# Window attention and local neighbour selection on one core: projections and feed-forward on 32-row tiles, shorter DVE sequences, an order written out for each engine, band copies on ACT

## The chip, the cores and the metric

The kernel runs on one core of a Trainium2 chip. Its time is the device time of one execution in microseconds. The median of three runs of the kernel before is 259.1 us (256.58 to 260.89).

## The reference, cut to what matters

The input x has 16 images of 32 channels by 32 x 32 pixels, in float32. Two blocks follow each other, each behind a normalisation of every channel, each with a residual.

```
x = x + attention(_gn(x))            # windows of 16 pixels, 4 heads of 8 channels
x = x + block(_gn(x))                # as the code below shows for one block

k = clip(connection_counts(x), None, 9)          # per pixel, from |x - upsampled(downsampled x)|
sim = einsum('bchw,bcjhw->bjhw', xn, pn)         # cosine with the 9 neighbours (3 x 3)
w = exp(sim_sorted) * (rank < k);  w = w / sum(w)
output = einsum('bcjhw,bjhw->bchw', patches_sorted, w)
enhanced = output + groupnorm(x) * gamma + beta
return enhanced + w2 @ relu(w1 @ enhanced + b1) + b2
```

The counts need the largest and the smallest difference of each image.

## The kernel before, in words

The 16 images are worked in four groups of four; a group lies on 128 partitions (4 images x 32 channels), 1,024 pixels along the free side. In attention a group has four quarters of 16 windows (the second number in calls such as `scores(g, n)`). The work is a software pipeline of three stages: in one turn a group `ga` begins attention, a group `gs` before it ends attention and goes through its similarities, and a group `gf` two before it ends with its weights, the aggregation and the feed-forward. Each engine has its own queue, worked strictly in the order of the program text; a semaphore wait at the head holds all behind it.

Attention: ACT normalises x into `xh` (L740); PE projects K, Q and V (L427, L433, L444); ACT copies K (L746), SP spreads it into `k_slots` by eight transfers a group (L395); V goes through DRAM into `v_slots`. Scores (L456 for the bias, L460) are shifted by their maximum on DVE (L988, L991), put through the exponential on ACT (L774), summed on DVE (L997, L1001), transposed on PE (L473) and copied by ACT (L779); the value step (L487) is normalised on DVE (L1012), turned to channels on PE (L497) and added to x (L1018).

Second block: DVE gets mean and variance (`second_norm`), ACT writes the normalised group into `x2p` (L787), of which there is one copy, padded by a pixel. DVE multiplies `x2p` by itself shifted four ways (L1066); GpSimd and ACT build the upsampled image, and the last GpSimd step subtracts it (L1344). PE sums the products over channels (L514), ACT copies the sums out (L823, L827), DVE takes lower bounds of the squared norms (`ssq`, L1077), a reciprocal root by integer guess and three Newton steps (L309 on), and similarities (L1088, L1092). The counts (L1114 to L1170) find extremes with 32 x 32 transposes on DVE. Comparisons (L1101) and PE matmuls (L530 to L539) give ranks; `weigh` (L1177 to L1189) gives weights. PE transposes them (L558), ACT copies them (L845), PE spreads them into a banded matrix, eight pieces of 512 columns (L573) in two banks by turns: ACT copies the even pieces (L850), DVE the odd (L1195). PE multiplies x2 transposed (L552) by the band (L586, `aggregate`), DVE adds into `enh` (L1200), and two matmul layers follow (L605, ACT's ReLU L856, L613) with the last addition (L1209) and the store. `second_input` of the next group overwrites `x2p`, so it waits for both calls of L1200:

```
            def second_input(g):
                act.wait_ge(s_gn2, GN2 * g + GN2)
                ...
                after(act, s_enh, g, 2, 0)
```

## Time and profile before

| | |
|---|---|
| median of three runs | 259.1 us |
| the profiled execution | 259.77 us |
| its span, first to last instruction | 257.9 us |
| PE busy | 196.8 us (76%), 3308 matmul instructions |
| DVE busy | 195.1 us (76%), 563 instructions |
| ACT busy | 115.1 us (45%), 196 instructions |
| GpSimd busy | 68.2 us (26%), 69 instructions |
| mean granted clock of PE | 0.894 of full speed |

The span is one execution. The 1.9 us between it and its time lie around it. An engine's busy time counts its instructions, not its waits.

### The profile page before, as it was taken

The page shows a single profiled execution, that of the slowest core. Times are in us where ns is not written, and L with a number is a line of the kernel's source. Part 1 is how long each engine was busy: PE and PEld are TensorE (multiplying, and loading weights), DVE is VectorE, ACT ScalarE, POOL GpSimd, SP SyncE. Part 2 cuts the span into 40 slices and gives each one's busy share as a digit, 9 for nine tenths or more (in the row PEclk, how much of TensorE's full clock was granted, in tenths as well). Part 3 has the DMA queues.
Part 4 walks back from the last instruction along what each step waited for, and adds up shares of the span by engine and source line. Part 5 has one row for each costly group of instructions (what it writes and reads, how often), then busy time and mean ns, then how long its engine had stood idle before and what let it go on. Part 6 is the DMA issues. An engine that isn't in the chain of part 4 may idle for free.

```text
span 257.9 us, 7768 instructions
## 1 busy us (share of the span) xinstructions
PE 196.8 (76%) x3308; PEld 141.9 (55%) x3308; DVE 195.1 (76%) x563; ACT 115.1 (45%) x196; POOL 68.2 (26%) x69
## 2 busy tenths in 40 slices
PE   0396699845879997999799799977697854377884
PEld 0144476724656794577568655666676242265731
DVE  2893757699799987999998879899968749853312
ACT  1461356134759542563884255553420453424140
POOL 9998000058300001870000048400000582000000
PEclk9997999965999999999999979999777998555599
DMA  5934205220003212102050220010000002000001
GB/s 152 315 52 135 65 3 81 85 81 3 4 4 51 33 64 58 48 4 86 0 84 0 103 68 3 30 59 0 0 3 5 0 3 81 1 3 0 3 3 81
DMA packets 8291, 11.93 MB, mean 46 GB/s; under 512 B 1600, under 2 KB 5952, under 8 KB 8256
## 3 DMA queue, kind: packets, MB, share of 16 engines
q1 hardware_dynamic: 8016, 11.30, 15.6%
q8 instruction: 26, 0.43, 0.7%
q10 hardware_dynamic: 240, 0.13, 0.2%
q14 instruction: 9, 0.07, 0.1%
HBM read 5.14 MB, written 4.19 MB: 36 GB/s over the span
## 4 chain that ended last, share of the span: by engine, by line
issue 58%; POOL 18%; PE 9%; DVE 7%; POOLq 6%; ACT 1%; DVEq 0%
POOL v_slots L1297 3%; POOL k_slots L1281 3%; POOLq L1330 3%; POOL enh L1344 3%; POOL up_d L1331 2%; POOL x2T L1334 2%; PE bank L586 2%; PE bank L605 2%; POOLq L1343 1%; PE bank L613 1%; PE bank L573 1%; POOLq L1335 1%; POOL tapsel L1302 1%; PE bank L514 1%; POOL enh L1341 1%
## 5 line engine op out<-in xcount | busy, mean ns | idle before, releaser
L1329 POOL TENSOR_TENSOR x2T<-x2p 128x512 f32<-128x512 f32 x4 | 6.5, 1620 | 138.2 <-ACT x2p L787 138.2
L1066 DVE TENSOR_TENSOR planes<-x2p 128x1088 f32<-128x1088 f32 x16 | 26.6, 1719 | 1.4 <-ACT x2p L787 1.4
L552 PE MATMUL bank<-par,x2p 128*102 128x128 f32 x128 | 21.6, 309 | 6.5 <-ACT x2T L840 6.0
L840 ACT ACTIVATE x2T<-bank 102x512 f32<-102x512 f32 x32 | 18.2, 597 | 10.8 <-PE bank L552 10.8
L586 PE MATMUL bank<-planes,x2T 102*32 102x32 f32 x1024 | 16.7, 236 | 7.6 <-issue 5.8
L514 PE MATMUL bank<-planes,par 128*32 128x170 f32 (+1 forms) x512 | 14.7, 270 | 9.8 <-DVE planes L1066 4.5
L552 PEld LDWEIGHTS bank<-par,x2p 128*102 128x102 f32 x128 | 16.3, 148 | 9.8 <-ACT x2T L840 7.9
L427 PE MATMUL bank<-xh,wk_n 128*128 128x512 f32 x16 | 9.7, 737 | 14.0 <-ACT xh L740 14.0
L487 PE MATMUL bank<-v_slots,probsT 128*32 128x128 f32 x512 | 18.1, 285 | 2.9 <-DMA v_slots<-v_mem 2.4
L586 PEld LDWEIGHTS bank<-planes,x2T 102*32 102x32 f32 x1024 | 15.5, 135 | 8.7 <-issue 6.4
L460 PE MATMUL bank<-k_slots,q_half 128*32 128x128 f32 x512 | 19.9, 303 | 0.0
L514 PEld LDWEIGHTS bank<-planes,par 128*32 128x32 f32 x512 | 12.4, 115 | 13.3 <-issue 8.9
L497 PE MATMUL bank<-tokens,attn 128*128 128x64 f32 x128 | 18.3, 288 | 0.4 <-DVE x_all L1018 0.4
L487 PEld LDWEIGHTS bank<-v_slots,probsT 128*32 128x32 f32 x512 | 13.6, 113 | 8.2 <-issue 7.4
L460 PEld LDWEIGHTS bank<-k_slots,q_half 128*32 128x32 f32 x512 | 14.7, 119 | 6.3 <-issue 6.1
L497 PEld LDWEIGHTS bank<-tokens,attn 128*128 128x128 f32 x128 | 16.3, 200 | 2.6 <-issue 2.5
L605 PE MATMUL bank<-enh,par 128*128 128x512 f32 x32 | 17.0, 655 | 0.9 <-ACT x2T L856 0.9
L774 ACT ACTIVATE probs<-probs 128x512 f32<-128x512 f32 x16 | 10.1, 631 | 15.6 <-DVE probs L991 15.2
L1012 DVE SCALAR_TENSOR_TENSOR attn<-bank,masks,precip 128x256 f32<-128x256 f32 x32 | 13.9, 477 | 4.0 <-PE bank L487 3.7
L1195 DVE COPY planes<-bank 102x512 f32<-102x512 f32 x16 | 11.0, 689 | 7.4 <-PE bank L573 7.3
L850 ACT ACTIVATE planes<-bank 102x512 f32<-102x512 f32 x16 | 9.6, 598 | 15.5 <-PE bank L573 15.5
L573 PE MATMUL bank<-wT,tapsel 108*102 108x128 bf16 x128 | 14.5, 258 | 1.7 <-issue 0.9
(157 smaller groups left out, 430.6 us busy)
## 6 DMA issues: line engine op xcount, KB each, us to landing
x_all<-in_x SPq DMA_DIRECT2D x4, 512.0 KB, 4.8
k_slots<-k_sb SPq DMA_DIRECT2D x32, 64.0 KB, 2.3
v_mem<-v_sb SPq DMA_DIRECT2D x4, 512.0 KB, 3.2
v_slots<-v_mem SPq DMA_DIRECT2D x32, 64.0 KB, 2.5
out<-x_all SPq DMA_DIRECT2D x4, 512.0 KB, 3.1
par<-in_par SPq DMA_DIRECT2D x1, 337.0 KB, 5.7
par<-in_par SPq DMA_DIRECT2D x8, 32.2 KB, 4.7
par<-in_par SPq DMA_DIRECT2D x8, 24.3 KB, 3.1
```

What stands on the lines that cost most here:

```text
L460: ins = pe.matmul(s[32 * (w % 4):32 * (w % 4 + 1), (w // 4) * P:(w // 4 + 1) * P], q_half[:, win * 32:(win + 1) * 32], k_v[:, :, win * WIN ...
L487: ins = pe.matmul(ps_o[32 * (w % 4):32 * (w % 4 + 1), (w // 4) * P:(w // 4 + 1) * P], probsT[:, (n % 2) * BANK + w * 32:(n % 2) * BANK + ( ...
L497: ins = pe.matmul(ps_oT[:, j * 64:(j + 1) * 64], attn[:, (n % 2) * BANK + j * P:(n % 2) * BANK + (j + 1) * P], tokens[:, :], start=True, s ...
L514: ins = pe.matmul(ps_z[32 * quad:32 * (quad + 1), at:at + (planes.stop - planes.start) * PW], pc("chansum", r8 * 32, 32), pl_v[:, planes, ...
L552: ins = pe.transpose(ps_xT[b % 2][0:REACH, r4 * P:(r4 + 1) * P], x2p[:, at:at + REACH], ident)
L573: ins = pe.matmul(ps_band[b % 2][0:REACH, x * P:(x + 1) * P], tapsel[0:TAPS, at:at + REACH], wT[0:TAPS, b * P:(b + 1) * P], start=True, st ...
L586: ins = pe.matmul(ps_agg[n][i * C:(i + 1) * C, r * W:(r + 1) * W], x2T[0:REACH, at:at + C], band_v[0:REACH, row // R8, row % R8, i, :], st ...
L605: pe.matmul(ps_hid[u][:, :], pc("w1", u * P, P), enh[:, n * BANK:(n + 1) * BANK], start=True, stop=True).then_inc(s_h, 1)
L840: act.activation(x2T[0:REACH, b * BANK:(b + 1) * BANK], ps_xT[b % 2][0:REACH, :], ACT.Copy) \
L1012: ins = dve.scalar_tensor_tensor(out[:, half], o[:, half], own, r, ALU.mult, ALU.mult)
L1066: dve.tensor_tensor(plane(q), x2p[:, PW:PW + ROWS], x2p[:, PW + shift:PW + shift + ROWS], ALU.mult) \
L1195: dve.tensor_copy(band[0:REACH, b * BANK:(b + 1) * BANK], ps_band[1][0:REACH, :]).then_inc(s_bandD, 1)
```

## The change

**Tiles on PE.** The projections of K and Q and both feed-forward layers were one matmul of 128 rows by 512 columns each. The weights are zero outside four blocks of 32 by 32, one per image. Now each is four matmuls of 32 rows; the second half of the pixels goes to other tiles than the first (its images come out rotated by one block, and K is spread accordingly).

**DVE.** The reciprocal root has eight steps and not eleven; the three `ssq` pieces are one operation; the first residual has two calls of 512 columns and not four of 256; the extremes are turned and spread by two PE transposes; two small steps of the counts are gone; five steps that only later work reads (`second_scales`) have left `second_norm`.

**Band copies.** All eight pieces of a group go through ACT; in the last group the odd ones stay on DVE.

**Transfers.** For the first group the first half of K and the spread of V go out from SP and ACT, half each, and scores begin with that half; V of that group is projected before Q, in banks 0 and 1. Later groups have ten transfers of K and not eight. The last group's result is stored in two halves.

**Orders.** The common loop over pipeline turns is gone; each engine has its calls written out. The sums over channels run in two parts.

On PE, from the second group's weight transpose to its aggregation (L558 is that transpose, L573 the band's pieces). Before, followed by one more V projection (L444) and the aggregation (L586):

```order
L558 MATMUL bank<-ident_b,ahead 108x128 x8
L473 MATMUL bank<-par,probs 128x128 x4
L552 MATMUL bank<-par,x2p 102x128 x4
L573 MATMUL bank<-wT,tapsel 102x128 x4
L497 MATMUL bank<-tokens,attn 128x64 x4
L573 MATMUL bank<-wT,tapsel 102x128 x4
L487 MATMUL bank<-v_slots,probsT 32x128 x16
L573 MATMUL bank<-wT,tapsel 102x128 x8
L444 MATMUL bank<-wv_n,xh 128x128 x4
L573 MATMUL bank<-wT,tapsel 102x128 x8
L497 MATMUL bank<-tokens,attn 128x64 x4
L573 MATMUL bank<-wT,tapsel 102x128 x8
```

The same place of the change, on PE (L639 the transpose, L654 the band, L520 and L524 scores, L551 values, L563 attention to channels), followed by one more L563 and the aggregation:

```order
L639 MATMUL bank<-ident_b,ahead 108x128 x8
L520 MATMUL bank<-bias,biassel 128x512
L524 MATMUL bank<-k_slots,q_half 32x128 x16
L654 MATMUL bank<-wT,tapsel 102x128 x8
L520 MATMUL bank<-bias,biassel 128x512
L524 MATMUL bank<-k_slots,q_half 32x128 x16
L654 MATMUL bank<-wT,tapsel 102x128 x8
L551 MATMUL bank<-v_slots,probsT 32x128 x16
L654 MATMUL bank<-wT,tapsel 102x128 x8
L563 MATMUL bank<-tokens,attn 128x64 x4
L654 MATMUL bank<-wT,tapsel 102x128 x8
```

The next group's first two score sets moved in from behind the aggregation; a probability transpose, a piece of x2 transposed and both V projections moved out, ahead of the weights' transpose.

On DVE, in the second group between the root and the comparisons; before, root steps (L320 to L326) and counts by turns:

```order
L1114 TENSOR_REDUCE minmax<-cnt 128x1
L1115 TENSOR_REDUCE minmax<-cnt 128x1
L323 SCALAR_TENSOR_TENSOR rs_t<-rs_t,ssq 128x102
L1118 STREAM_TRANSPOSE minmax<-minmax 128x32
L326 SCALAR_TENSOR_TENSOR rnorm<-rs_t,rnorm 128x102
L1122 TENSOR_REDUCE mm_q<-minmax 32x4 x4
L320 TENSOR_TENSOR rs_t<-rnorm 128x102
L1127 TENSOR_REDUCE mm_q<-mm_q 32x4
L323 SCALAR_TENSOR_TENSOR rs_t<-rs_t,ssq 128x102
L1130 COPY mm_b<-mm_q 32x32
L326 SCALAR_TENSOR_TENSOR rnorm<-rs_t,rnorm 128x102
L1134 STREAM_TRANSPOSE mm_b<-mm_b 32x32
```

The change on DVE for the same group, behind its comparisons, up to the first steps of the levels (L1337 normalises a quarter of the next group's attention, L1376 to L1389 are `second_scales`):

```order
L1443 TENSOR_REDUCE minmax<-cnt 128x1
L1444 TENSOR_REDUCE minmax<-cnt 128x1
L1337 SCALAR_TENSOR_TENSOR attn<-bank,masks,precip 128x32x8 x2
L1451 TENSOR_REDUCE mm_q<-bank 2x4
L1455 COPY mm_b<-mm_q 2x128
L1376 TENSOR_TENSOR scn<-rs,var 128x1
L1379 TENSOR_TENSOR scn<-scn,rs 128x1
L1384 TENSOR_TENSOR scn<-scn,par 128x1
L1388 TENSOR_SCALAR base<-scn,rs 128x1
L1389 SCALAR_TENSOR_TENSOR base<-scn,nm,bb 128x1
L1464 COPY mm<-bank 128x2
L1468 TENSOR_SCALAR mm<-mm 128x1
```

Both transposes, the ten small reductions and copies around them and the alternation are gone; the five scale steps moved in, behind the comparisons.

On ACT, the second group's band copies and the next second normalisation; before:

```order
L845 ACTIVATE wT<-bank 108x1024
L779 ACTIVATE probsT<-bank 128x512
L840 ACTIVATE x2T<-bank 102x512
L850 ACTIVATE planes<-bank 102x512 x4
L767 ACTIVATE v_sb<-bank 128x4x8x16 x2
L787 ACTIVATE x2p<-x_all,nm,rs 128x32x32
```

The same place of the change on ACT (L1069 the band copies, L995 a copy of transposed probabilities, L990 an exponential):

```order
L1064 ACTIVATE wT<-bank 108x1024
L1069 ACTIVATE planes<-bank 102x512
L995 ACTIVATE probsT<-bank 128x512
L1069 ACTIVATE planes<-bank 102x512 x5
L990 ACTIVATE probs<-probs 128x512
L1069 ACTIVATE planes<-bank 102x512 x2
L1003 ACTIVATE x2p<-x_all,nm,rs 128x32x32
```

Eight copies stand where four stood, with a copy and an exponential of the next groups' attention among them; the V copies moved ahead.

The diff, cut to its core:

```diff
         def rsqrt(st, dve, y, a, n):
-            st.did(dve.tensor_scalar(guess, a.bitcast(I32), 1, None, ALU.logical_shift_right))
-            st.did(dve.tensor_scalar(y.bitcast(I32), guess, -1.0, RSQRT_MAGIC, ALU.mult, ALU.add))
-            for _ in range(3):
...
+            st.did(dve.tensor_scalar(y.bitcast(I32), a.bitcast(I32), -0.5, RSQRT_MAGIC, ALU.mult, ALU.add))
+            st.did(dve.tensor_tensor(t, y, y, ALU.mult))
+            st.did(dve.scalar_tensor_tensor(t, t, -0.375 * RSQRT_A, a, ALU.mult, ALU.mult))
+            st.did(dve.scalar_tensor_tensor(y, t, 0.375 * RSQRT_A * RSQRT_B, y, ALU.add, ALU.mult))
+            st.did(dve.tensor_tensor(t, y, y, ALU.mult))
+            st.did(dve.scalar_tensor_tensor(t, t, 64.0 / 9.0, a, ALU.mult, ALU.mult))
+            st.did(dve.scalar_tensor_tensor(t, t, -10.0 / 3.0, t, ALU.add, ALU.mult))
+            st.did(dve.scalar_tensor_tensor(y, t, 5.0, y, ALU.add, ALU.mult))
...
             def project_k(g):
-                    pe.matmul(ps_kq[n][:, :], wk_n[:, :], xh[:, n * BANK:(n + 1) * BANK], start=True, stop=True) \
-                      .then_inc(s_proj, 1)
+                    for i in range(NI):
+                        own, at = slice(i * C, (i + 1) * C), (i - n) % NI * C
+                        ins = pe.matmul(ps_kq[n][at:at + C, :], wk_n[own, own], xh[own, n * BANK:(n + 1) * BANK],
+                                        start=True, stop=True)
+                    ins.then_inc(s_proj, 1)
...
             def scores(g, n):
                 if n == 0:
-                    pe.wait_ge(s_kslots, 16 * LABELS * (g + 1))
+                    if g == 0:
+                        pe.wait_ge(s_kfirst, 16 * LABELS)
+                    else:
+                        pe.wait_ge(s_kslots, 16 * KDMA[g + 1])
...
+            def turn_extremes(g):
+                pe.wait_ge(s_ends, 3 * g + 2)
+                pe.transpose(ps_ends[0:2, 0:P], minmax[:, :], ident).then_inc(s_endsT, 1)
+            def spread_extremes(g):
+                pe.wait_ge(s_ends, 3 * g + 3)
+                pe.transpose(ps_ends[:, P:P + 2], mm_b[:, :], ident[0:2, 0:2]).then_inc(s_endsT, 1)
...
             def ffn_hidden(g, ga, n):
+                if n == 1:
+                    pe.wait_ge(s_hc, 4 * g + 2)
                 for u in range(2):
-                    if n == 1:
-                        pe.wait_ge(s_hc, 4 * g + u + 1)
-                    pe.matmul(ps_hid[u][:, :], pc("w1", u * P, P), enh[:, n * BANK:(n + 1) * BANK],
-                              start=True, stop=True).then_inc(s_h, 1)
+                    for i in range(NI):
+                        own = slice(i * C, (i + 1) * C)
+                        at = (i + u) % NI * C
+                        ins = pe.matmul(ps_hid[u][at:at + C, :], pc("w1", u * P + i * C, C)[own],
+                                        enh[own, n * BANK:(n + 1) * BANK], start=True, stop=True)
+                    ins.then_inc(s_h, 1)
+            def ffn_out(g):
+                pe.wait_ge(s_hc, 4 * g + 4)
+                for turn in range(2):
+                    if turn == 1:
+                        pe.wait_ge(s_half, g + 1)
...
             def second_input(g):
-                act.wait_ge(s_gn2, GN2 * g + GN2)
+                act.wait_ge(s_gn2, GN2 * g + GN2 - 5)
...
             def copy_band(g, b):
-                act.activation(band[0:REACH, b * BANK:(b + 1) * BANK], ps_band[0][0:REACH, :], ACT.Copy) \
-                   .then_inc(s_bandA, 1)
+                act.activation(band[0:REACH, b * BANK:(b + 1) * BANK], ps_band[b % 2][0:REACH, :], ACT.Copy) \
+                   .then_inc(s_bandc[b % 2], 1)
...
             def first_residual(g, n):
-                dve.wait_ge(s_oT, NB * g + n + 1)
-                xt = xg(g, n * WB * WIN, WB * WIN)
-                dve.scalar_tensor_tensor(xt, ps_oT[:, 0:WB * WIN], pc("bv"), xt, ALU.add, ALU.add).then_inc(s_x1, 1)
+                dve.wait_ge(s_oT, NB * g + 2 * n + 2)
+                xt = xg(g, n * BANK, BANK)
+                dve.scalar_tensor_tensor(xt, ps_oT[:, :], pc("bv"), xt, ALU.add, ALU.add).then_inc(s_x1, 1)
...
-                for dy, at in ((0, NS * PW), (1, 0), (2, (NS + 4) * PW)):
-                    st.did(dve.tensor_scalar(ssq[:, dy * PW:(dy + 1) * PW], z_all[:, at:at + PW], 1e-24, None, ALU.max))
+                st.did(dve.tensor_scalar(ssq[:, :].rearrange("p (r q) -> p r q", q=PW), rows3, 1e-24, None, ALU.max))
...
+            def spread(g):
+                st.did(dve.tensor_reduce(mm_q[:, :], ps_ends[0:2, 0:P].rearrange("p (q i r) -> p i q r", q=QUADS, i=NI),
+                                         AXES, ALU.max))
+                dve.tensor_copy(mm_b[:, :].rearrange("p (q i r) -> p q i r", q=QUADS, i=NI),
+                                mm_q[:, :].unsqueeze(1).unsqueeze(3).broadcast_to([2, QUADS, NI, R8])) \
+                   .then_inc(s_ends, 1)
```

## Rows read from the trace of the kernel before

**Rows 1.** Busy time by stretch: columns named in the second line.

```profile
core 0: us, PE busy (x) PEld busy (x) DVE busy (x) ACT busy (x) POOL busy (x), PEclk, DMA share, GB/s
24.20:52.50 28.30, 24.34 (x369) 17.47 (x369) 19.11 (x53) 11.16 (x17) 0.77 (x6) 0.96 0.24 57
52.50:100.63 48.13, 37.90 (x769) 29.98 (x773) 43.18 (x125) 25.50 (x44) 11.24 (x9) 0.89 0.15 36
100.63:149.69 49.06, 43.95 (x833) 32.42 (x826) 44.46 (x127) 27.34 (x46) 11.03 (x9) 1.00 0.19 51
149.69:200.40 50.71, 43.09 (x791) 32.40 (x783) 44.07 (x127) 21.50 (x38) 11.01 (x9) 0.87 0.05 17
200.40:257.90 57.50, 37.21 (x509) 24.08 (x507) 29.56 (x79) 20.19 (x33) 11.24 (x9) 0.76 0.05 20
```

**Rows 2.** Waits: engine, line, whom for: us in total, times, longest.

```profile
ACT x2p L787 <- DVE enh L1200: 19.0, 3, 6.8
```

**Rows 3.** Busy time by stretch, columns as in rows 1: links b and c.

```profile
66.89:84.91 18.02, 15.84 (x255) 11.41 (x244) 16.98 (x70) 13.15 (x23) 0.00 (x0) 1.00 0.17 27
84.91:100.54 15.63, 13.63 (x390) 12.26 (x393) 13.36 (x40) 5.96 (x10) 0.00 (x0) 1.00 0.14 43
114.84:133.47 18.63, 16.66 (x272) 12.21 (x271) 17.59 (x71) 12.76 (x21) 0.00 (x0) 1.00 0.23 55
133.47:149.60 16.13, 13.57 (x390) 12.24 (x393) 13.35 (x40) 5.96 (x10) 0.00 (x0) 1.00 0.18 57
164.28:182.86 18.58, 13.54 (x265) 10.76 (x263) 17.54 (x71) 8.39 (x15) 0.00 (x0) 1.00 0.08 31
182.86:200.30 17.44, 14.86 (x354) 13.17 (x355) 13.68 (x39) 4.38 (x7) 0.00 (x0) 0.71 0.01 3
214.82:232.92 18.10, 9.12 (x110) 7.17 (x110) 14.35 (x63) 6.61 (x11) 0.00 (x0) 0.58 0.08 30
232.92:247.58 14.66, 11.94 (x302) 9.58 (x303) 4.26 (x6) 3.90 (x6) 0.00 (x0) 0.59 0.00 1
```

**Rows 4.** Timeline of GpSimd, cycle 2: start, us, line, operation, shapes.

```profile
112.43 2.19 POOL L1344 TENSOR_TENSOR enh<-x2p,enh 128x1024 f32<-128x1024 f32 x1 [0.16 <-issue]
```

**Rows 5.** Timeline of DVE, cycle 2 and (last row) the tail.

```profile
114.42 0.42 DVE L1077 TENSOR_SCALAR ssq<-ahead 128x34 f32<-128x34 f32 x3
...
115.37 0.27 DVE L320 TENSOR_TENSOR rs_t<-rnorm 128x102 f32<-128x102 f32 x1
...
120.10 1.00 DVE L1088 TENSOR_TENSOR sims<-ahead,rnorm 128x32 f32<-128x32 f32 x9
...
122.93 0.19 DVE L1152 TENSOR_TENSOR cnt<-cnt 128x32 f32<-128x32 f32 x1
...
124.36 1.83 DVE L1101 TENSOR_TENSOR ahead<-sims 128x256 bf16<-128x256 f32 x8
...
128.60 0.45 DVE L1177 SCALAR_TENSOR_TENSOR wts<-bank,esim 128x288 f32<-128x288 f32 x1
...
212.70 2.12 DVE L1077 TENSOR_SCALAR ssq<-ahead 128x34 f32<-128x34 f32 x3 [3.57 <-ACT ahead L827]
```

**Rows 6.** Timeline of PE: one step of each kind, the last at the lower clock.

```profile
135.96 1.08 PE L497 MATMUL bank<-tokens,attn 128*128 128x64 f32 x8 [0.22 <-DVE x_all L1018]
137.19 1.08 PE L487 MATMUL bank<-v_slots,probsT 128*32 128x128 f32 x32
...
154.83 1.98 PE L605 MATMUL bank<-enh,par 128*128 128x512 f32 x4
...
187.64 1.94 PE L487 MATMUL bank<-v_slots,probsT 128*32 128x128 f32 x32
```

**Rows 7.** Costliest groups: busy us, mean ns of one; idle before, releaser.

```profile
L1195 DVE COPY planes<-bank 102x512 f32<-102x512 f32 x16 | 11.0, 689 | 7.4 <-PE bank L573 7.3
L850 ACT ACTIVATE planes<-bank 102x512 f32<-102x512 f32 x16 | 9.6, 598 | 15.5 <-PE bank L573 15.5
```

**Rows 8.** Timeline of SP's queue, the first group's K transfers.

```profile
15.36 5.02 SPq L395 DMA_DIRECT2D k_slots<-k_sb  x8
```

More of the change, by code:

```diff
@@ new lines, in _ @@
+            final(0, 0)
+            shift_scores(2, 3)
+            final(0, 1)
+            sims_of = similarities(Steps(dve, s_sel, N_SEL, 1), 1)
+            for _ in range(5):
+                next(sims_of)
+            next(sims_of)
+            next(sims_of)
+            normalise_attn(2, 0)
+            run(sims_of)
+            run(compare(1))
+            run(extremes(1))
+            normalise_attn(2, 1)
+            run(spread(1))
+            run(second_scales(1))
+            run(levels(1))
```

1009 lines of the change are left out of this document (681 added, 328 removed).

## The prediction

> **What bounds the kernel now.** I read four views, in this order: busy time by stretch, the waits, the timelines of DVE and GpSimd, and PE's timeline at both levels of its clock.
>
> The boundaries of the stretches in [rows 1] are the four starts of ACT's second normalisation (L787). So the span is a head of 52.5 us (24.2 and 28.3), three cycles of 48.1, 49.1 and 50.7, and a tail of 57.5. In the three cycles DVE is busy for 43 to 44 us and PE for 38 to 44, so a sum of busy time would call DVE the bound and would promise each microsecond that DVE is spared. The waits say otherwise: L787 waits for the second addition into enh (L1200) in every cycle [rows 2], since x2p has one copy and the group before still reads it. From one L787 to the next runs one chain, and it sets the cycle. I cut it into three links: a, from L787 to the end of the row sums ssq (L1077); b, from there to the end of the weights' last part (L1189); c, from there to the end of the second L1200. Windows between these ends [rows 3] give b of 18.0, 18.6, 18.6 and, in the tail, 18.1; c of 15.6, 16.1, 17.4 and 14.7. What is left of a cycle, less 0.1 us from L1200 to L787, is a: 14.4, 14.2, 14.6 and in the tail 14.4. After c the tail has 10.3 more (feed-forward, last sum, store). Inside b DVE is busy for 17 to 17.6 of 18 to 18.6, so b is DVE's. Inside c PE is busy for 13.6 of 16.1 and DVE has spare time, so c is PE's with ACT's copies between.
>
> Link a ends not when DVE comes to ssq, but when GpSimd lets it. GpSimd's last subtraction of the upsampling ends at 112.43 + 2.19 = 114.62 [rows 4], 14.0 after L787; in cycle 2 DVE starts ssq at 114.42 and its three pieces end at 114.84. In the tail the same three pieces start at 212.70 and take 2.12 us [rows 5]; they end at 214.82, where a reads 14.4 again.
>
> **The change, part by part.**
>
> *Link a.* GpSimd's chain is untouched, and ACT still feeds it in the same places. DVE comes to ssq earlier now (after second norm: two sums, four products, two shifts, two last additions), but the single wide ssq is the same kind of operation and must wait for the same subtraction. I take no gain: 14.8, 14.5 and 14.4 for cycles 2, 3 and the tail. Bounds: 13.0 if the wide form starts at once, 15.5 if ACT's two additional calls ahead of GpSimd's inputs hold it. In cycle 1 the copy of all sums stands behind the absolute difference on ACT, which itself waits for GpSimd, so after 14.0 come an ACT pass of 1024 columns and one of 374 (1.1 and 0.5, scaled from 0.60 for 512, [rows 7]) and ssq: 16.1.
>
> *Link b.* After: eight steps of the reciprocal root at 0.30 from start to start (0.27 busy, [rows 5], and the 0.03 by which the next starts later) are 2.4; nine products 1.0 and their scale 0.4; the two extremes 0.2; the two small steps of the spread 0.55 (not in the trace: below, two narrow steps, 0.4; above, twice that); the comparisons 1.8; nine narrow steps of the levels at 0.21 (0.19 busy) are 1.9; the last rank matmul, an estimate, 0.4; the weights 4.9 (128.60 to 133.47). Sum 13.55. What else stands in the list between them is counted: a normalisation in cycle 1 (two operations over 256 columns, 0.8 by the 0.69 for 512 of [rows 7] and a second start), so 14.4; two of them and five steps of the scales (1.0) in cycle 2, so 16.2; two and a last addition (512 columns, 0.6) in cycle 3, so 15.8; two last additions and a rank chain at the lower clock (0.7) in the tail, so 15.5. Against [rows 3] that is 3.6, 2.4, 2.8 and 2.6 less. The turn of the extremes goes from DVE to two PE transposes; they hide behind the normalisations and comparisons. If that cover were gone, each would cost about 0.5 us, two a cycle.
>
> *Link c.* PE's list from the weights' transpose to the aggregation had a probability transpose, one of x2T, a value step, two attention transposes and two V projections between the band's matmuls, about 5.95 us; now it has two score sets, a value step and two attention transposes, at 1.4 (as many matmuls of the value step's shape, 1.08, and a bias matmul), 1.08 and 1.08 each about 5.9 [rows 6]. So c stays. The band's eight copies now go through ACT: 0.60 each [rows 7], some 0.5 from start to start, 4 us in all, behind PE's list of about 9 us. They cost nothing as long as PE's insertions cover them; without that cover the last copy would end 1 to 2 us later. DVE is spared four copies of 0.69 [rows 7], but DVE waits in c anyway, so those 2.8 us are no gain. I take 15.8, 15.9 and 15.5; cycle 3 was 17.4 with a granted clock of 0.71, and is put between that and a full clock. Bounds 14.5 and 17.5.
>
> *Tiled matmuls.* A full 512-column matmul takes about 0.93 us (two in 1.98, [rows 6]); twelve a group are 11 us. The tiled halves use different tiles and two banks, so that two run side by side: at best 5.5 us a group less, at worst nothing. The trace of before has column strips: sixteen 128-column value matmuls in 1.08 us [rows 6], 0.068 each, where 0.93 for 512 columns is 0.23 for 128, so 3.4 run at once. It has no tiles of 32 rows. I take nearly the best, 0.95 a pair. But all twelve stand outside c, and ahead of the ranks in b PE has time; on the path lie only the head's (about 0.9) and those of the last feed-forward.
>
> *The last feed-forward.* Its matmuls shrink, but the second hidden half now waits for both ReLUs of the first, and the output for all four: 0.95, two ReLUs 1.3, 0.95, 1.3, 1.9, two last additions 1.3, and the store. Before, the same stretch to the end took 10.3, store included; its matmuls were 3.7 longer, the ReLUs behind them. I take no gain; bounds 1 better, 1.5 worse.
>
> *The head.* The first scores wait for half of the keys only, sent from two queues: four issues at 0.63 (5.02 for eight, [rows 8]) and no longer eight. With V copied ahead, they start some 1.6 us earlier, so DVE starts at 22.6 and not 24.2. From 24.2 to 52.5 DVE was busy for 19.1 [rows 1]; three root steps, five scale steps and two of four residual calls leave, about 1.5, so 17.6. All waits gone would give 40.3, all waits kept (9.2) 49.5. The new list runs the first group with little between, and only the fourth transpose waits for the next group's Q copies; I take 4.3 of waits, 44.5, a gain of 8.0.
>
> The tiles are also the place where a rule speaks against the change. What the rows show is above: strips of columns overlap, strips of rows aren't tried. The Trainium skill, TensorEngine Tiling (Array Packing), section Gotcha 1: PSUM Pressure, says that different row tiles can't use one PSUM bank at the same time; each tiled half here sends four row tiles into one bank, on different partitions. By that rule the kernel would be far slower (the fourth rival); by the rows it would not.
>
> **Sum.** Head 8.0. Cycle 1: a -1.7, b 3.6, c -0.2, so 1.7. Cycle 2: -0.6, 2.4, 0.2, so 2.0. Cycle 3: 0.1, 2.8, 1.9, so 4.8. Tail: 2.6. Together 19.1. The profiled execution took 259.8 (span 257.9 and 1.9 around it); less 19.1 it is 240.7. The median of the runs, 259.1, is 0.7 below that execution, so I say 240.
>
> **The rivals.**
>
> First: the queues take back part of it. Scores of the next group now stand between the weights' transpose and the band, and wait for ten key transfers that SP issues in about 6.3 us, some 20 us into the cycle, and that land hardly a microsecond ahead of need; ACT's exponentials for that group stand among the band's copies. For: the margins are small. Against: V and Q had them too. At 2 to 3 us a cycle, 247 to 249.
>
> Second: the chain is shorter than I think: a single ssq isn't held (1 us a cycle), and c, with two banks filled and copied in turn, loses 2 us. Over three cycles and the tail that is about 12: 228. Against: [rows 5] show ssq held.
>
> Third: PE's clock falls. In cycle 3 the granted clock in c was 0.71, and a value step took 1.94 there, not 1.08 [rows 6]; in the tail it was 0.58 [rows 3]. Less PE work leaves more idle time. If all c of the cycles ran at the lower level (1.2 GHz), their 13.6 busy us would become 24.5, 11 a cycle and with the ranks about 12: 36 in all, so 276. It decides from about half of the three links on.
>
> Fourth, on the other side: the tiles of one half take turns. Each 512-column matmul would then be four in a row, 3.7 and not 0.93, so 33 us more PE time per group, where PE has 5 to 10 idle in a cycle: about 30 a cycle and 25 in head and tail, 355. It decides once a half takes over 1.5 times 0.93. Against it: the overlap of column strips. If only the pairs don't overlap, nothing changes in the cycles, and head and tail lose 4: 244.
>
> That the change does nothing at all I exclude: it removes 2 to 3 us of steps from b, where DVE has under 1 us idle.
>
> **How the numbers follow.** Forecast 240 (its own range 231 to 249): 0.66. First rival 0.15, second 0.09, third 0.05, fourth 0.03, else 0.02. To hold 8 in 10 the range takes the forecast's own, most of the first rival and part of the second: 230 to 251. A measurement of this kernel tells about 2% from no change. Faster by over 2% (below 253.9) is the forecast, the second, and most of the first: 0.87. Within 2%: 0.05. Slower: 0.08.
>
> **What would show it.** L787 starts near 44.5, 91, 138 and 184; ssq ends with GpSimd's subtraction, not earlier; b at 14 to 16; c as before although PE's busy time falls by some 20 us and DVE's by some 25. Wrong it would be if c shrank or grew by over 2 us (then it was the copies or the clock, and the granted clock says which), if PE's first scores of a group waited for keys, or if a tiled half took over 1.3 us.

## The result, and the profile after

| | before | after |
|---|---|---|
| median of the runs taken together | 259.8 us (4 runs) | 240.9 us (4 runs) |
| ratio, 95% interval | | 0.932, 0.919 to 0.946 |
| span of the profiled execution | 257.9 us | 239.1 us |
| PE busy | 196.8 us | 180.7 us |
| DVE busy | 195.1 us | 177.0 us |
| mean granted clock of PE | 0.894 | 0.912 |

The forecast was 240 with a range of 230 to 251. The total came out; the parts did not come out as they were priced. Head and tail were put 3.0 and 1.9 too fast, the cycles 0.9, 1.9 and 1.9 too slow. That these errors cancelled is luck.

Busy time by stretch, after the change, cut at the four starts of the second normalisation (L787 before, L1003 after). It answers to [rows 1].

```profile
core 0: us, PE busy (x) PEld busy (x) DVE busy (x) ACT busy (x) POOL busy (x), PEclk, DMA share, GB/s
24.10:47.50 23.40, 21.72 (x357) 15.35 (x356) 17.32 (x41) 11.35 (x19) 0.81 (x6) 0.95 0.20 43
47.50:93.06 45.56, 39.57 (x954) 31.89 (x957) 39.92 (x105) 28.54 (x49) 11.23 (x9) 0.96 0.19 50
93.06:138.26 45.20, 39.79 (x967) 29.64 (x963) 41.02 (x104) 26.94 (x48) 9.66 (x9) 1.00 0.20 53
138.26:182.27 44.01, 35.48 (x862) 26.88 (x846) 36.62 (x97) 22.95 (x40) 11.25 (x9) 0.96 0.04 15
182.27:239.10 56.83, 34.37 (x664) 21.29 (x656) 28.20 (x67) 21.16 (x34) 11.24 (x9) 0.75 0.05 20
```

The head is 47.5 (52.5 before), the cycles 45.56, 45.20 and 44.01 (48.1, 49.1, 50.7), the tail 56.83 (57.5). That is 5.0, 2.6, 3.9, 6.7 and 0.7, in all 18.8 us of span: 13.1 of it in the cycles, hardly any in the tail, where the clock is as low as it was.

The same execution by links b and c (four pairs, group by group), as in [rows 3]:

```profile
63.40:78.35 14.95, 14.12 (x232) 10.99 (x224) 12.90 (x51) 9.32 (x18) 0.00 (x0) 0.89 0.21 36
78.35:92.73 14.38, 13.10 (x419) 11.22 (x423) 12.72 (x37) 7.70 (x13) 0.00 (x0) 1.00 0.18 60
105.68:123.26 17.58, 14.53 (x246) 11.14 (x244) 16.08 (x58) 11.33 (x21) 1.87 (x1) 1.00 0.26 62
123.26:138.17 14.91, 13.33 (x422) 11.39 (x430) 13.21 (x32) 6.25 (x11) 0.00 (x0) 1.00 0.23 74
151.45:168.54 17.09, 12.14 (x204) 10.27 (x196) 14.96 (x54) 8.64 (x16) 1.03 (x1) 0.90 0.08 32
168.54:182.18 13.64, 11.87 (x368) 10.13 (x368) 10.32 (x32) 5.36 (x9) 0.00 (x0) 1.00 0.02 4
194.62:212.54 17.92, 11.97 (x148) 7.74 (x132) 14.88 (x51) 6.15 (x11) 1.86 (x1) 0.74 0.08 31
212.54:227.32 14.78, 10.53 (x312) 8.27 (x312) 4.26 (x7) 3.41 (x5) 0.00 (x0) 0.65 0.01 2
```

GpSimd's column shows something new: b now begins while GpSimd still works (1.87, 1.03, 1.86), where it was 0.00 before. Link a (from L1003 to the end of ssq) is 15.9, 12.6, 13.2 and, in the tail, 12.35.

The timelines of DVE and GpSimd in cycle 2 say what happened at that border (columns as in [rows 4, 5]):

```profile
105.34 2.21 POOL L1763 TENSOR_TENSOR enh<-x2p,enh 128x1024 f32<-128x1024 f32 x1 [0.16 <-issue]
105.42 0.26 DVE L1410 TENSOR_SCALAR ssq<-ahead 128x102 f32<-128x102 f32 x1 [0.35 <-ACT ahead L1044]
105.71 1.91 DVE L319 TENSOR_SCALAR rnorm<-ssq 128x102 int32<-128x102 int32 x1
...
136.11 0.74 DVE L1526 SCALAR_TENSOR_TENSOR enh<-x2p,scn,bank 128x512 f32<-128x512 f32 x1
137.42 0.75 DVE L1526 SCALAR_TENSOR_TENSOR enh<-x2p,scn,bank 128x512 f32<-128x512 f32 x1 [0.57 <-PE bank L667]
```

The wide ssq ran at once (0.26 us) while GpSimd's subtraction worked. The first root step behind it was held instead, until 107.62, when the subtraction had ended (107.55). The hold moved by one instruction, out of a and into b. The last two rows show c's end: DVE runs straight into the first addition without a wait, and waits only 0.57 for the second. DVE and PE now end c within about half a microsecond of each other.

Link c has a part that repeats and a part that does not. From the weights' end to the first matmul of the aggregation it took 9.2, 9.2 and 11.2 before (the last at the lower clock; 9.1 at full clock in a later run of the old order) and 8.30, 8.84 and 7.84 after; in all later runs with the same text and full clock these three come again within 0.02. The aggregation behind it has one pause in which the profile shows PE waiting for nothing (`issue`). Here it is in cycle 2, two rows before and two after:

```profile
142.65 3.81 PE L586 MATMUL bank<-planes,x2T 102*32 102x32 f32 x248
148.49 0.30 PE L586 MATMUL bank<-planes,x2T 102*32 102x32 f32 x8 [2.02 <-issue]
...
132.10 2.50 PE L667 MATMUL bank<-planes,x2T 102*32 102x32 f32 x158
135.72 1.67 PE L667 MATMUL bank<-planes,x2T 102*32 102x32 f32 x98 [1.12 <-issue]
```

In the three cycles the pause is 1.47, 2.02 and 1.30 before and 1.11, 1.12 and 0.82 after; in the runs below it is anything from 0.8 to 1.9. Its cause stays open. It was not in the forecast, and it makes c of one text differ by up to 0.7 between executions at full clock.

The head, in the timelines of all engines: DVE's first shift starts at 24.12, as before (24.2). One execution says little here: in the seven later kernels with the same head it starts between 22.8 and 24.1, and the first L1003 between 46.3 and 47.4.

```profile
12.77 2.48 SPq L377 DMA_DIRECT2D k_slots<-k_sb  x4
15.79 2.83 ACTq L377 DMA_DIRECT2D k_slots<-k_sb  x4
18.72 1.45 ACT L974 ACTIVATE q_half<-bank,qbias,masks 128x512 f32<-128x512 f32 x2 [2.40 <-issue]
21.60 0.59 PE L520 MATMUL bank<-bias,biassel 96*128 96x512 bf16 x1 [4.31 <-ACT q_half L974]
24.12 0.69 DVE L1313 TENSOR_REDUCE negmax<-bank 128x32 f32<-128x512 f32 x1 [4.31 <-PE bank L524]
```

The first scores no longer wait for keys but for Q, whose copies stand on ACT behind ACT's own four transfer issues (15.79 + 2.83 = 18.62).

PE's timeline, the output part of the feed-forward in cycle 1's group and the last feed-forward:

```profile
99.97 2.31 PE L705 MATMUL bank<-x2T,w_n 32*32 32x512 f32 x32
...
226.46 1.09 PE L689 MATMUL bank<-enh,par 32*32 32x512 f32 x16
229.00 1.09 PE L689 MATMUL bank<-enh,par 32*32 32x512 f32 x16 [1.45 <-ACT x2T L1080]
231.44 3.64 PE L705 MATMUL bank<-x2T,w_n 32*32 32x512 f32 x32 [1.34 <-ACT x2T L1080]
```

At full clock two tiled halves take 1.09, where two full matmuls took 1.98 [rows 6]: four row tiles into one bank did run side by side. The Trainium skill, TensorEngine Tiling (Array Packing), section Gotcha 1: PSUM Pressure, would have them take turns; the trace says otherwise here. In the last group the output part takes 3.64 instead of 2.31, at a lower clock (0.58).

### The profile page after: what moved, and what is told of

Its sections match the earlier page's. It is cut to its first block, busy times and chain, and to the rows that moved or that the text cites. A ratio compares the mean times of both kernels' runs of the same rounds, so it can differ in the third digit from the quotient of the medians.

```text
span 239.1 us, 8814 instructions
## 1 busy us (share of the span) xinstructions
PE 180.7 (76%) x3860; PEld 131.4 (55%) x3860; DVE 177.0 (74%) x460; ACT 120.3 (50%) x208; POOL 67.0 (28%) x69
## 3 DMA queue, kind: packets, MB, share of 16 engines
q1 hardware_dynamic: 8192, 10.91, 15.3%
## 4 chain that ended last, share of the span: by engine, by line
issue 55%; POOL 19%; PE 9%; POOLq 7%; DVE 6%; ACT 2%; ACTq 0%; DVEq 0%
POOL v_slots L1716 3%; POOL k_slots L1700 3%; POOLq L1749 3%; POOL enh L1763 3%; POOL x2T L1753 2%; POOL up_d L1750 2%; POOL enh L1760 2%; PE bank L667 2%; POOLq L1754 2%; PE bank L633 2%; PE bank L705 2%; POOLq L1762 1%; PE bank L654 1%; POOL tapsel L1721 1%; ACT x2T L1080 1%
## 5 line engine op out<-in xcount | busy, mean ns | idle before, releaser
L584 PEld LDWEIGHTS bank<-planes,par 128*32 128x32 f32 x768 | 13.5, 114 | 12.6 <-ACT planes L1036 6.7
L551 PE MATMUL bank<-v_slots,probsT 128*32 128x128 f32 x512 | 18.4, 287 | 1.8 <-DVE attn L1337 1.8
L584 PE MATMUL bank<-planes,par 128*32 128x102 f32 (+2 forms) x768 | 15.5, 235 | 5.5 <-ACT ahead L1044 2.6
L1069 ACT ACTIVATE planes<-bank 102x512 f32<-102x512 f32 x28 | 15.5, 596 | 8.1 <-PE bank L654 8.1
L524 PE MATMUL bank<-k_slots,q_half 128*32 128x128 f32 x512 | 19.2, 294 | 0.3 <-issue 0.3
L1337 DVE SCALAR_TENSOR_TENSOR attn<-bank,masks,precip 128x256 f32<-128x256 f32 x32 | 13.8, 474 | 4.9 <-PE bank L551 3.3
L563 PE MATMUL bank<-tokens,attn 128*128 128x64 f32 x128 | 16.6, 275 | 0.4 <-DVE attn L1337 0.4
L524 PEld LDWEIGHTS bank<-k_slots,q_half 128*32 128x32 f32 x512 | 14.1, 117 | 5.2 <-issue 5.0
L551 PEld LDWEIGHTS bank<-v_slots,probsT 128*32 128x32 f32 x512 | 14.0, 115 | 4.9 <-issue 4.3
L563 PEld LDWEIGHTS bank<-tokens,attn 128*128 128x128 f32 x128 | 15.5, 192 | 1.1 <-DVE attn L1337 0.6
L1080 ACT ACTIVATE x2T<-bank,b1p 128x512 f32<-128x512 f32 x16 | 10.0, 678 | 10.5 <-PE bank L689 10.5
L654 PE MATMUL bank<-wT,tapsel 108*102 108x128 bf16 x128 | 12.9, 249 | 2.5 <-issue 1.4
L1313 DVE TENSOR_REDUCE negmax<-bank 128x32 f32<-128x512 f32 x16 | 10.7, 670 | 5.4 <-PE bank L524 5.3
L995 ACT ACTIVATE probsT<-bank 128x512 f32<-128x512 f32 x16 | 9.4, 589 | 9.2 <-PE bank L537 9.2
L705 PE MATMUL bank<-x2T,w_n 32*32 32x512 f32 x128 | 11.5, 783 | 3.2 <-ACT x2T L1080 2.7
```

The source lines that it names most:

```text
L524: ins = pe.matmul(s[32 * (w % 4):32 * (w % 4 + 1), (w // 4) * P:(w // 4 + 1) * P], q_half[:, win * 32:(win + 1) * 32], k_v[:, :, win * WIN ...
L551: ins = pe.matmul(ps_o[32 * (w % 4):32 * (w % 4 + 1), (w // 4) * P:(w // 4 + 1) * P], probsT[:, (n % 2) * BANK + w * 32:(n % 2) * BANK + ( ...
L563: ins = pe.matmul(ps_oT[:, at:at + 64], attn[:, (n % 2) * BANK + j * P:(n % 2) * BANK + (j + 1) * P], tokens[:, :], start=True, stop=True)
L584: ins = pe.matmul(ps_z[32 * quad:32 * (quad + 1), at:at + (planes.stop - planes.start) * PW], pc("chansum", r8 * 32, 32), pl_v[:, planes, ...
L654: ins = pe.matmul(ps_band[b % 2][0:REACH, x * P:(x + 1) * P], tapsel[0:TAPS, at:at + REACH], wT[0:TAPS, b * P:(b + 1) * P], start=True, st ...
L705: ins = pe.matmul(ps_agg[n][i * C:(i + 1) * C, :], w2_n[at:at + C, u * P + at:u * P + at + C], hid[at:at + C, (2 * n + u) * BANK:(2 * n + ...
```

## The experiments

All but one are the changed kernel with one edit. Kernels that did not run together are compared by their ratio to the kernel before, which ran beside each (0.932 for the change itself); one percent is 2.6 us. By the time alone only four edits of the changed kernel can be told from it: the split band, the filled tail, head and tail together, and all edits. For the others the links in the trace decide. Links and granted clocks are those of each kernel's profiled execution.

**The tiles taken back.**

```diff
-for i in range(NI): ... pe.matmul(ps_kq[n][at:at + C, :], wk_n[own, own], xh[own, ...])
+pe.matmul(ps_kq[n][:, :], wk_n[:, :], xh[:, ...])      # the same for Q, hidden and output
```

> The changed kernel with its 32-row tiles taken back: each half of K and Q, each hidden half and each output part is one full 512-column matmul again (0.93 us, two in 1.98) instead of a half of sixteen tile matmuls (1.09 a pair). The images of every second half then stand in another order, so the values of the output differ; the amount of work is that of the kernel before. Theory (the tiles lie off the path in the cycles): the three cycles stay within 0.5 us each of the 45.6, 45.2 and 44.0 of the changed kernel; head and tail together 3 to 6 longer; 244 to 247. Rival (PE's busy time sets the cycle): twelve matmuls a group at 0.45 us more are 5.4 a cycle, 16 in the three, with head and tail 260 to 263.

Measured: 243.8 us, ratio 0.939 (0.933 to 0.944). The cycles were 45.15, 46.39 and 45.20 (-0.4, +1.2, +1.2), the head 1.5 longer, the tail 0.4 shorter. PE had 37.7 us of work in the tail instead of 34.4 and kept a clock of 0.84 instead of 0.75:

```profile
185.75:242.20 56.45, 37.67 (x575) 23.24 (x574) 28.15 (x67) 21.28 (x34) 11.23 (x9) 0.84 0.05 20
```

So the rival (PE's busy time sets the cycle) is out, by 16 us. The time alone does not tell what the tiles are worth. In the trace the head is 49.0, where the kernels with tiles and the same transfers have 46.3 to 47.5, and links a and b together are 1.1 and 0.8 longer in cycles 2 and 3; in the tail no gain shows. In cycle 2 they matter since DVE waits 2.74 for the output part (4.03 us, not 2.31) ahead of its shifts; my 0.5 a cycle was too small.

**One more DVE operation in b, and the same in c.**

```diff
+def more(g): dve.tensor_tensor(junk[:, :], par[:, 0:1536], par[:, 0:1536], ALU.add)
+more(g)                 # in b: ahead of run(levels(g))
 weigh(st, g)
+more(g)                 # in c, the other kernel
```

> The changed kernel with one more DVE addition (1536 columns, into a buffer that nobody reads, an estimate of 1.7 us from 1.23 for 1088 columns) in each group, in link b, ahead of the steps of the levels. Theory (link b is DVE's, and every step in it is on the path): b is longer by the whole operation in all three cycles and the tail, 6.8 in all; about 247.5. Rival (something else sets the cycle, and DVE's steps only fill it): less than 2 in all, 241 to 243.

> The same additional DVE operation (1.7 us) right behind the weights' last step, so at the start of link c. The prediction's step (c is PE's, DVE has time to spare there, so work taken off DVE in c is no gain): nothing, below 1 us in all, 241 to 242. Rival, from the profile of the changed kernel, where DVE is busy up to the first addition into enh and only the second waits for PE, 0.57 and 0.76 us: c grows by about 1.0 in each of the cycles, nothing or 0.5 in the tail, where DVE has time; 244 to 245.

Measured: 246.1 us, ratio 0.945 (0.938 to 0.952), and 245.8 us, 0.945 (0.938 to 0.952). The operation took 1.74. In b it made b longer by 1.8 and 1.8 in cycles 1 and 2, but by only 0.4 in cycle 3 and 0.3 in the tail. In these two the changed kernel's DVE waits for PE, in a stretch of lower clock (0.81 and 0.74):

```profile
160.97 0.16 DVE L1464 COPY mm<-bank 128x2 f32<-128x2 f32 x1 [1.27 <-PE bank L605]
...
207.81 0.46 DVE L1497 SCALAR_TENSOR_TENSOR wts<-bank,esim 128x288 f32<-128x288 f32 x1 [2.03 <-PE bank L620]
```

The new operation fell into these waits. In cycle 3 its own run had full clock and no wait there; its b of 17.45 is the 15.7 of the two later runs with full clock (root with two operands; head and tail) and the operation. So b is DVE's wherever PE has its full clock. In c the operation made c longer by 2.4, 1.5 and 0.7, and not in the tail (-0.6). Up to the aggregation, so without the pause, it is 1.55, 1.43, 0.63 and nothing. So c isn't free for DVE, as the prediction had it, and the rival holds, with more than its 1.0 in two of the three cycles.

**The band's odd copies back on DVE, and the band's edit alone on the kernel before.**

```diff
 # the changed kernel, DVE, all groups (ACT keeps the even ones)
+copy_band_late(g, 1) ... copy_band_late(g, 7)
 # the kernel before, ACT, all groups but the last (DVE none there)
-copy_band(gf, 0); copy_band(gf, 2); copy_band(gf, 4); copy_band(gf, 6)
+for b in range(0, XB, 1 if gf < G - 1 else 2): copy_band(gf, b)
```

> The changed kernel with the odd copies of the band on DVE in all groups, as before the change (in the last group they are there in both). The prediction's step (ACT's copies and DVE's cost the same, DVE waits in c anyway): the time stays, 240 to 242, links c stay at 14.4, 14.9 and 13.6. Rival (in the new order DVE has only 0.6 to 0.8 us to spare in c): four copies of 0.69 make c longer by about 2.1 in each cycle, 247 to 248.

> The kernel before with the band's odd copies moved from DVE to ACT in all groups but the last, and nothing else. The prediction's step (DVE waits in c anyway, the 2.8 us are no gain): no change, 259 to 260, c at 15.6, 16.1 and 17.4. Rival (DVE's list ends last in c): c shorter by 1.5 to 2 in each cycle, 254 to 255. If ACT's eight copies in a row are the longer way, c grows by 1 to 2 and the time is 262 to 265.

Measured: undone in the new kernel, 247.5 us, ratio 0.952 (0.945 to 0.959), so about 5 us worse than the change, a part of it by the clock, as shown below. Alone in the old kernel, 258.2 us, ratio 1.001 (0.996 to 1.006): nothing. Link c of cycle 2 with the copies split in the new order (first row) and with ACT's eight copies in the old order (second):

```profile
126.05:142.47 16.42, 13.44 (x422) 11.36 (x430) 15.40 (x36) 4.42 (x7) 0.00 (x0) 1.00 0.21 67
...
131.93:147.81 15.88, 13.48 (x390) 12.26 (x393) 10.91 (x36) 7.92 (x14) 0.00 (x0) 1.00 0.18 56
```

In the old order DVE's busy time in c falls from 13.35 [rows 3] to 10.91 and c moves by 0.25: PE is last there, as predicted. In the new order DVE has 15.40 of 16.42, and its two additions run without a wait (`L1524 ... x2` in one row):

```profile
140.88 1.59 DVE L1524 SCALAR_TENSOR_TENSOR enh<-x2p,scn,bank 128x512 f32<-128x512 f32 x2
...
147.06 0.75 DVE L1200 SCALAR_TENSOR_TENSOR enh<-x2p,scn,bank 128x512 f32<-128x512 f32 x1 [1.60 <-PE bank L586]
```

The second row, from the old order, waits 1.60 for PE. In the new order PE waits for DVE: its transposes of attention stand behind a normalisation on DVE that the copies delay, by 1.64 where the change has 0.41:

```profile
135.64 1.10 PE L563 MATMUL bank<-tokens,attn 128*128 128x64 f32 x8 [1.64 <-DVE attn L1336]
```

With the copies split, c is 17.4, 16.4 and 17.5: 3.0 and 1.5 longer in cycles 1 and 2. The 3.9 of cycle 3 is the clock's, granted at 0.61 there and 1.00 in the change (the last run of all has ACT's copies, 0.61 too, and 17.4), and a part of cycle 1's 3.0 may be (0.90). Cycle 2 is clean, at 1.00 in both. So the edit is worth nothing by itself, and in the new order 1.5 us in the one cycle at the same clock (1.8 up to the aggregation). The new order puts the next group's scores, and with them two shifts and their sums, into DVE's part of c.

**The held root step, in two ways.** First rows with gaps, then a step with two tensor operands.

```diff
-ssq = sb("ssq", [P, 3 * PW])              # and rnorm, and a scratch
+ssq = sb("ssq", [P, 3 * (PW + 2)])        # used as 3 rows of PW
```
```diff
-dve.tensor_scalar(y.bitcast(I32), a.bitcast(I32), -0.5, RSQRT_MAGIC, ALU.mult, ALU.add)
+dve.scalar_tensor_tensor(y.bitcast(I32), a.bitcast(I32), -0.5, magic[:, :], ALU.mult, ALU.add)
```

> The changed kernel with the row sums, the root and its scratch in rows of 36 places, of which 34 are used, so that the first step of the reciprocal root reads and writes with gaps, as the single sum ahead of it does. Theory (what GpSimd's subtraction holds back is a DVE step on operands without gaps; the one with gaps ran in 0.26 us while GpSimd worked): the step takes 0.3 us instead of 1.91, 1.08 and 1.89; b is 1.6 shorter in cycle 2, up to 0.8 in cycle 3 and nothing to 1.6 in the tail, where DVE waits for PE's turn of the extremes and for the ranks; 237 to 239. Rival (any first root step is held until GpSimd is through): durations as they were, 241.

> The changed kernel, in which the first step of the reciprocal root over the 102 row sums takes its constant from a buffer instead of as a number, so that it has two tensor operands (scalar_tensor_tensor) and no longer one. The single sum with gaps on both sides was held in the run with the spaced root (2.22 us), and the one with gaps on one side was not (0.26). Theory now (held are DVE steps with one tensor operand in SBUF, of the same form on both sides; those with two are only slowed, as DVE's products at 1.55 us instead of 1.24 while GpSimd works): the step takes 0.3 to 0.6 us instead of 1.91, 1.08 and 1.89. DVE comes to its later steps sooner, but waits longer for PE's turns of the extremes, as with the spaced root (0.44 and 2.07): at most 1 of the 1.6 is left in cycle 2, nothing in cycle 3 and the tail; 239.5 to 241. Rival (whatever DVE step stands there is held until GpSimd is through): durations and time as they were.

Measured: 243.1 us, ratio 0.938 (0.931 to 0.944), and 239.3 us, 0.926 (0.920 to 0.931), neither to be told from the change. The theories of both runs on the form fell. Cycle 2 of the first, then of the second:

```profile
104.44 2.20 POOL L1765 TENSOR_TENSOR enh<-x2p,enh 128x1024 f32<-128x1024 f32 x1 [0.16 <-issue]
104.50 2.22 DVE L1412 TENSOR_SCALAR ssq<-ahead 128x102 f32<-128x102 f32 x1 [0.35 <-ACT ahead L1045]
106.76 0.23 DVE L320 TENSOR_SCALAR rnorm<-ssq 128x102 int32<-128x102 int32 x1
...
104.65 0.26 DVE L1415 TENSOR_SCALAR ssq<-ahead 128x102 f32<-128x102 f32 x1 [0.36 <-ACT ahead L1048]
104.94 1.96 DVE L321 SCALAR_TENSOR_TENSOR rnorm<-ssq,magic 128x102 int32<-128x102 int32 x1
```

With gaps on both sides ssq is held again (2.22). With gaps on its input alone it is not (0.26, in all eleven kernels that have it so). Two tensor operands are held like one (1.96). The Trainium skill, VectorE: DVE Perf Modes, section What auto-detection actually checks, states that an operation with a single source takes its two-port mode where source and target lie in SBUF and their outermost dimensions are both even or the same. The Trainium skill, SBUF — State Buffer, section SBUF: two separate sides, states that a DVE operation in such a mode needs a port pair that is shared with GpSimd and locked for a whole instruction, and that one with two SBUF sources does so too, against a GpSimd operation that reads SBUF. By these two rules all three cases come out as they did: three rows onto three rows are the same, 102 onto 102 are both even, and three rows onto one stretch of 102 are neither. A root step that escapes in the same way as ssq was not tried.

**The head's queues.**

```diff
-for a in range(0, LABELS, 2):        # SP
+for a in range(LABELS):
     first_half(sp, a)
...
-send_first_half()                    # ACT, four issues
 copy_q(0)
+send_second_half()                   # ACT, four of the eight that were SP's
```

> The changed kernel with all eight transfers of the first half of the keys issued by SP, and ACT issuing four of the second half behind its four Q copies instead of four of the first half ahead of them. Theory (ACT's Q copies stand behind 2.83 us of its own issues): the Q copies start at 17.3 instead of 18.7, the first scores at about 20.2 instead of 21.6, and the first L1003 comes 1.0 to 1.5 earlier; 239 to 240. Rival (SP's eight issues of about 5 us, and the landing behind them, are as late as the Q copies were, or the values' transfers fall behind): no change, 241.

Measured: 241.3 us, ratio 0.928 (0.919 to 0.937); the difference to the change is below what these runs tell apart. In the trace the step does what it should: Q's copies start at 16.91, the first scores at 19.82 (21.60), the first L1003 at 45.07 (47.5). Against all kernels with the change's head (first L1003 at 46.3 to 47.5, on average 46.9) the three that have this edit (45.07 here, 46.24 and 44.82 in two runs below) gain about 1.5 us.

```profile
13.20 5.02 SPq L377 DMA_DIRECT2D k_slots<-k_sb  x8
16.91 0.78 ACT L978 ACTIVATE q_half<-bank,qbias,masks 128x512 f32<-128x512 f32 x1 [0.77 <-PE bank L492]
...
19.82 0.38 PE L524 MATMUL bank<-bias,biassel 96*128 96x512 bf16 x1 [2.95 <-ACT q_half L978]
```

**Unread matmuls in the tail's waits.**

```diff
+def fill(n):                                  # bank 2 is free in the tail
+    for _ in range(n): pe.matmul(bank[2][:, :], ident_b[:, :], tapsel[:, 0:BANK], ...)
+fill(10)
 transpose_weights(3)                          # and six more places
```

> The changed kernel with 50 matmuls of 512 bf16 columns into a free bank, whose results nobody reads, put ahead of PE's waits in the tail: 12 and 5 in the feed-forward and sums, 9 ahead of the turn of the extremes, 10 and 4 around the weights' transpose, 5 and 5 in the last feed-forward. Theory (PE falls to the lower clock when it starts again after a wait, and that is what the tail's matmuls lose): the granted clock of the tail rises from 0.75 to over 0.9, L705 in the tail falls from 3.64 to about 2.4 us, link c of the tail by 3, in all 4 to 6 less; 235 to 237. Rival (the additional matmuls delay what waits behind them, and the clock stays): 241 to 245.

Measured: 236.7 us, ratio 0.911 (0.904 to 0.919), the largest gain of any single edit. From the last L1003 to the end 52.0 instead of 56.8, with a granted clock of 0.96 instead of 0.75 (52.0 to 52.2 in the three kernels with this filling, 55.1 to 56.8 in the four with the change's tail); c of the tail is 13.1 (14.8), the output part 2.31 (3.64).

```profile
183.00:235.00 52.00, 36.51 (x709) 20.74 (x706) 28.18 (x67) 20.88 (x34) 11.24 (x9) 0.96 0.06 22
...
228.73 2.31 PE L705 MATMUL bank<-x2T,w_n 32*32 32x512 f32 x32 [0.16 <-ACT x2T L1093]
```

**Head and tail together; the turn of the extremes sooner; all of it.**

```diff
 transpose_x2(2, 2, 3)
+spread_extremes(2)
 values(3, 1)
 transpose_x2(2, 3, 4)
-spread_extremes(2)
```

> The order of the head's queues (all first halves of the keys on SP) and the filled waits of the tail together. Theory (two separate places): the head's 1.0 to 2 and the tail's 4.8 add up, first L1003 at 45 to 46, 52 from the last L1003 to the end; 234 to 235.5. Rival (the earlier head only moves a wait into the first cycle): 236.5.

> The changed kernel with the second turn of the extremes in the third cycle taken ahead of a step of the values and four transposes on PE. Theory (in that cycle DVE waits 1.27 us for PE's turn L605, which is why one more DVE operation in b cost only 0.4 there): the wait is gone, b of cycle 3 is 15.8 to 16 instead of 17.1; 239.5 to 240. Rival (the step of the values that now comes later holds DVE's scaling of the attention, which stands ahead of the weights): b stays, 241.

> The head's queues, the filled waits of the tail and the sooner turn of the extremes together, and seven more unread matmuls ahead of the sums of the differences in the third cycle, where PE waits for 1.99 us and then often runs at the lower clock. Theory (the length of cycle 3 varies with PE's clock between that wait and the ranks, granted 0.62 to 1.00 in the runs so far, and DVE's wait for the turn with it, 2.2 to 0 us): the granted clock there is 1.00 in every look, no wait for the turn, b of cycle 3 at most 15.8; the time 232.5 to 234.5. Rival (what is left in cycle 3 is given back in c, where DVE and PE end within 0.8 us of each other): as without these two edits, 234.7.

Measured: head and tail, 234.7 us, ratio 0.908 (0.903 to 0.913): the lowest of all, faster than the change and than the kernel before, but not to be told from the filled tail alone; the first L1003 came at 46.24, later than expected. The sooner turn, 238.0 us, 0.922 (0.916 to 0.928), not to be told from the change by its time: b of cycle 3 is 15.8 instead of 17.1 and DVE's wait of 1.27 is gone. Taken alone that proves little, since the wait goes with PE's clock. Here is the clock granted from 15 to 24 us into cycle 3, and DVE's wait for that turn, in the kernels with the old place of the turn (but for the one with one more operation in b) and, in the last line, with the new one:

```
granted clock   wait for the turn, us
1.00            none, none              (root with two operands; head and tail)
0.81            1.27, 1.23, 1.31        (the change; filled tail; tiles taken back)
0.62            2.17, 2.42, 2.07, 2.19  (more in c; split band; spaced root; head's queues)
0.81            none                    (the turn taken sooner)
```

The last line against the second is the evidence, though from one execution: the same clock, and no wait.

All edits together: 235.1 us, 0.913 (0.907 to 0.919), not better. The wait was gone and the clock in b at 1.00, as meant, but in c of the same cycle it fell, and c took 17.4 instead of 13.6 (DVE waited 3.01 and 2.77 for PE):

```profile
162.00:182.00 20.00, 17.37 (x404) 15.73 (x410) 12.75 (x37) 6.41 (x11) 0.00 (x0) 0.66 0.01 3
```

That is the rival of that run: given back in c. Why the clock fell there in this execution stays open.

## Why the prediction was right in sum and wrong in parts

**What sets the cycle: right.** PE's sum of busy time does not: with its full matmuls back the three cycles were 2.0 us longer, not 16. DVE's sum is not ruled out by the change itself: in the cycles it fell by 14.2 us, and they by 13.1. The band's edit in the old order rules it out there: DVE had 2.5 us less in each of cycles 1 and 2, at the same clock, and they were 0.1 and 0.3 shorter. In the new order DVE's steps are on the path in b and, as its operation in c shows, there too, but not at the end of a, where DVE waits for ACT and GpSimd.

**Link a: missed** by 2.2, 1.3 and 2.1 in cycles 2, 3 and the tail ("the single wide ssq is the same kind of operation and must wait for the same subtraction"). The lower bound, 13.0, came, or a little less: 12.6, 13.2, 12.35. Cycle 1's 15.9 was the 16.1 worked out.

**Link b: missed** by 0.6, 1.4, 1.3 and 2.4. The list of steps was priced well: in cycle 1, where nothing is held, 14.95 against 14.4 (14.05 at full clock in four later kernels). But the hold went into the first root step (1.91 - 0.27 = 1.6, 0.8 and 1.6 more in cycles 2, 3 and the tail). The rest is PE at a lower clock: the step "they hide behind the normalisations and comparisons" fell in cycle 3, where the turn of the extremes cost 1.27 at 0.81 (and nothing at 1.00), and in the tail the ranks cost a wait of 2.03, where 1.1 was allowed. Since the hold only moved, a + b was 30.9, 30.2, 30.3 and 30.3 against 30.5, 31.0, 30.3 and 29.9. That is why a and b held together. The total needed c as well, which was 1.4, 1.0 and 1.9 faster than forecast and made up for the head and the last feed-forward.

**Link c: missed** by 1.4, 1.0 and 1.9 ("so those 2.8 us are no gain"). PE's insertions came about as listed (5.6 from start to start; the terms given for them add up to 6.0, not 5.9). Up to the aggregation c lost 0.9, 0.3 and, against full clock, 1.3; the pause in the aggregation, which the forecast did not have, was 0.4, 0.9 and 0.5 shorter, and why stays open. In cycle 3 the clock was 1.00 and not between 0.71 and 1. And the reason given for DVE's copies holds for the old order, as the band's edit alone shows, but not for the new one, in which they would stand behind the shifts. I priced an edit against the order that the same change replaces.

**Tiles: right** in kind (a pair 1.09, taken as 0.95), and off the path in the cycles but for about 1 us in two of them.

**The last feed-forward: the upper bound came.** No gain was taken, 1.5 worse was the bound, and 1.5 worse it was (11.8 from c to the end, 10.3 before). With full matmuls in the new order that stretch takes 12.7 (242.2 - 229.5), 2.4 more than before: PE's waits for the ReLUs show there as 0.87 and 0.78, and the output part took 0.4 more (4.03, 3.60 before), the clock being 0.94 and not 1.00. The tiles give 0.9 back at the change's clock (0.81), and nearly all of it at full clock (10.4 with the waits filled, and in the split band's run, which had full clock there without).

**The head: missed** by 3.0, and by 1.8 to 2.9 in the later kernels with the same head. In this execution half is the step "they start some 1.6 us earlier": what they wait for had passed from the keys to Q, behind ACT's issues. I had counted SP's four issues as removed and not ACT's four as added ahead of its copies. The other half is waits behind it: 23.4 - 17.3 = 6.1, where 4.3 was taken.

**The rivals.** Late keys and ACT's exponentials: did not come. A shorter chain: its two mechanisms came, each in part (ssq not held; c shorter by 1 to 2), but the first was paid back in b. The falling clock: not in c of the cycles here, but in c of cycle 3 in two later runs (0.61), in the tail, and in b of cycle 3 in several. Tiles taking turns: no.

## What to carry to other kernels

Price an edit against the order that it will run in, not the one it replaces: the same band copies were worth nothing in the old list and 1.5 us in a cycle of the new. When a wait has a cause that stays (here an engine holding another's operation), ask which instruction comes next to it, since the wait moves there. And where one chain alternates between engines, look at the granted clock of each stretch before shortening matmuls: in this tail shorter matmuls only made the waits longer, and unread work in the waits gave 3 to 5 us.
